# Inverse norms and inverse deviations as powers on GpSimd, in a two-block transformer kernel

### Which function is being tuned?

```python
def l2norm(t):
    return t / jnp.maximum(jnp.linalg.norm(t, axis=-1, keepdims=True), 1e-12)
def attn_layer(x, Wqkv, qs, ksc, Wo):
    ...                                   # q, k, v of 16 heads from x @ Wqkv
    q = l2norm(q) * qs
    k = l2norm(k) * ksc
    q = q * cos * scale + rotate_half(q) * sin * scale
    k = k * cos * inv + rotate_half(k) * sin * inv
    out = local_attention(q, k, v)        # softmax over the own and the previous window
    return out.transpose(0, 2, 1, 3).reshape(b, n, INNER) @ Wo
def ffn_layer(x, g, bln, W1, b1, W2, b2):
    mu = x.mean(-1, keepdims=True)
    var = ((x - mu) ** 2).mean(-1, keepdims=True)
    xn = (x - mu) / jnp.sqrt(var + 1e-05) * g + bln
    a, gate = jnp.split(xn @ W1 + b1, 2, -1)
    return a * jax.nn.gelu(gate, approximate=False) @ W2 + b2
for i in range(6):
    x = attn_layer(shift_tokens(x), ...) + x
    x = ffn_layer(shift_tokens(x), ...) + x
```

### What does the change do?

For each half of q and k, GpSimd takes the larger of the sum of squares and 1e-24 and raises it to the power of minus one half, one operation each, in place of VectorE's ten. For each layer norm, GpSimd forms the variance and raises it to minus one half, in place of VectorE's eight operations. The constant factors that the Newton steps left in their results go out of the rotary tables, the gains and two VectorE operations. GpSimd issues the new operations at the beats INVERSE_NORM and INVERSE_DEV; all other beats stay.

```diff
-NORM_STEPS = ((21, 24, 28, 30, 32, 34, 38, 44, 45, 47), (61, 65, 68, 70, 72, 73, 74, 76, 77, 78)), ((37, 39, 41, 45, 50, 55, 58, 60, 64, 66), (71, 77, 86, 91, 92, 94, 95, 97, 99, 100))
-DEV_STEPS = (182, 183, 184, 186, 188, 189, 190, 191), (173, 176, 179, 182, 184, 186, 188, 190)
 ADD = (12, 22, 56, 67), (28, 35, 47, 84)
+INVERSE_NORM = (13, 57), (29, 68)
+INVERSE_DEV = 182, 173
 SCALE_QK = (49, 52, 81, 85), (69, 73, 101, 104)
...
+            nc.gpsimd.memset(minus_half[:, :], -0.5).then_inc(cleared, 1)
...
+            def inverse_norm(l, t, h):
+
+                at = slice(HEADS * h, HEADS * h + HEADS)
+                pool.wait_ge(summed[t], 4 * l + 2 * h + 2)
+                nc.gpsimd.tensor_scalar(n2[t][:, at], n2[t][:, at], 1e-24, None, ALU.max).then_inc(guarded[t], 1)
+                pool.wait_ge(guarded[t], 2 * l + h + 1)
+                nc.gpsimd.tensor_tensor(rn[t][:, at], n2[t][:, at], minus_half[:, :], ALU.pow).then_inc(normed[t], 1)
+
+            def inverse_dev(n, t):
+
+                pool.wait_ge(csq_done[t], n + 1)
+                nc.gpsimd.tensor_scalar(var[t][:, :], var[t][:, :], 1.0 / DIM, EPS, ALU.mult, ALU.add).then_inc(spread[t], 1)
+                pool.wait_ge(spread[t], n + 1)
+                nc.gpsimd.tensor_tensor(rdev[t][:, :], var[t][:, :], minus_half[:, 0:1], ALU.pow).then_inc(deviated[t], 1)
...
             def scale_qk(l, t, j):
                 pool.wait_ge(added[t], 4 * l + j + 1)
-                pool.wait_ge(norm_ops[t], NORM_OPS * (2 * l + j // 2 + 1))
+                pool.wait_ge(normed[t], 2 * l + j // 2 + 1)
...
             def normal(n, t):
 
-                dve.wait_ge(dev_ops[t], DEV_OPS * (n + 1))
+                dve.wait_ge(deviated[t], n + 1)
...
             def sum_squares(l, t, j):
 
                 dve.wait_ge(squared[t], 4 * l + j + 1)
+                need(dve, normed[t], 2 * l + j // 2 - 1)
...
-                for h in range(2):
-                    if s in NORM_STEPS[t][h]:
-                        norm_step(l, t, h, NORM_STEPS[t][h].index(s))
...
-                if s in DEV_STEPS[t]:
-                    dev_step(l + 1, t, DEV_STEPS[t].index(s))
```

More of the change, by code:

```diff
@@ L37 @@
 EPS = 1e-5
[L38 to L46, removed]
 QK_SCALE = 8.0
@@ L131, in constants @@
     cos, sin = np.cos(freqs), np.sin(freqs) * sign
-    rotary = np.stack([cos * scale * QK_SCALE, sin * scale * QK_SCALE, cos / scale, sin / scale], 1) / NORM_MULTIPLE
+    rotary = np.stack([cos * scale * QK_SCALE, sin * scale * QK_SCALE, cos / scale, sin / scale], 1)
     rotary = rotary.astype(np.float32)
@@ L245, in both @@
             return [sb(f"{name}{t}", shape) for t in range(TILES)]
-        n2, rn, guess = both("n2", [PARTS, 2 * HEADS]), both("rn", [PARTS, 2 * HEADS]), both("guess", [PARTS, HEADS])
-        product = both("product", [PARTS, HEADS])
+        n2, rn = both("n2", [PARTS, 2 * HEADS]), both("rn", [PARTS, 2 * HEADS])
+        minus_half = sb("minus_half", [PARTS, HEADS])
         nm_high, nm_low = ([sb(f"{name}{t}", [PARTS, HEADS], BF16) for t in range(TILES)] for name in ("nm_high", "nm_low"))
@@ L251, in postln_kernel @@
         csq, xn, xg = both("csq", [PARTS, PARTS]), both("xn", [PARTS, PARTS]), both("xg", [PARTS, PARTS])
-        var, rdev, vguess = both("var", [PARTS, 1]), both("rdev", [PARTS, 1]), both("vguess", [PARTS, 1])
-        gains = sb("gains", [PARTS, LAYERS])
+        var, rdev = both("var", [PARTS, 1]), both("rdev", [PARTS, 1])
         gate, hid = both("gate", [PARTS, 3, PARTS]), both("hid", [PARTS, 3, PARTS])
@@ L262, in postln_kernel @@
         y_stored = sems("y_stored")
-        cleared, halves_ready, tables_ready, qb8_ready, gains_ready = sem("cleared"), sem("halves_ready"), sem("tables_ready"), sem("qb8_ready"), sem("gains_ready")
+        cleared, halves_ready, tables_ready, qb8_ready = sem("cleared"), sem("halves_ready"), sem("tables_ready"), sem("qb8_ready")
         proj1, v1_done, qk1_stored, v1_stored = sem("proj1"), sem("v1_done"), sem("qk1_stored"), sem("v1_stored")
@@ L276, in postln_kernel @@
         scored, maxed, high_done, low_done, shifted, exped, sums_done, pv_done, recip_done, ctx_ready = (sems(n) for n in ("scored", "maxed", "high_done", "low_done", "shifted", "exped", "sums_done", "pv_done", "recip_done", "ctx_ready"))
-        norm_ops = sems("norm_ops")
-        wo_done, ln_in, centred, csq_done, dev_ops, xn_done, xn_turned, xg_done = (
-            sems(n) for n in ("wo_done", "ln_in", "centred", "csq_done", "dev_ops", "xn_done", "xn_turned", "xg_done"))
+        guarded, normed = sems("guarded"), sems("normed")
+        wo_done, ln_in, centred, csq_done, spread, deviated, xn_done, xn_turned, xg_done = (
+            sems(n) for n in ("wo_done", "ln_in", "centred", "csq_done", "spread", "deviated", "xn_done", "xn_turned", "xg_done"))
         gates_done, factors_done, gelu_done, hid_done, w2_done, y_out = (sems(n) for n in ("gates_done", "factors_done", "gelu_done", "hid_done", "w2_done", "y_out"))
@@ L369, in _ @@
             last.then_inc(cleared, 1)
+            nc.gpsimd.memset(minus_half[:, :], -0.5).then_inc(cleared, 1)
+            pool.wait_ge(cleared, 2)
             pool.wait_ge(consts_in, 16 * 4)
@@ L379, in add @@
                 nc.gpsimd.tensor_tensor(qs[t][j], qs[t][j], qc[t][j % 2], ALU.add).then_inc(added[t], 1)
+            def inverse_norm(l, t, h):
[9 more added lines that the diff above has]
+                nc.gpsimd.tensor_tensor(rdev[t][:, :], var[t][:, :], minus_half[:, 0:1], ALU.pow).then_inc(deviated[t], 1)
+            for t in range(TILES):
+                inverse_dev(0, t)
             def scale_qk(l, t, j):
                 pool.wait_ge(added[t], 4 * l + j + 1)
-                pool.wait_ge(norm_ops[t], NORM_OPS * (2 * l + j // 2 + 1))
+                pool.wait_ge(normed[t], 2 * l + j // 2 + 1)
                 nc.gpsimd.tensor_tensor(heads(qs[t][j]), heads(qs[t][j]), rn[t][:, HALF_HEADS * j:HALF_HEADS * j + HALF_HEADS].unsqueeze(2)
@@ L389, in beat, with last_beats @@
                     add(l, t, ADD[t].index(s))
+                if s in INVERSE_NORM[t]:
+                    inverse_norm(l, t, INVERSE_NORM[t].index(s))
+                if s == INVERSE_DEV[t]:
+                    inverse_dev(l + 1, t)
                 if s in SCALE_QK[t]:
                     scale_qk(l, t, SCALE_QK[t].index(s))
-            over_beats(beat, lambda t, s: None)
+            def last_beats(t, s):
+                if s == INVERSE_DEV[t] - CENTRE[t]:
+                    inverse_dev(LAYERS + 1, t)
+            over_beats(beat, last_beats)
         @block.tensor
@@ L651, in square_dev @@
                 act.wait_ge(centred[t], n + 1)
-                need(act, dev_ops[t], DEV_OPS * n)
+                need(act, deviated[t], n)
                 nc.scalar.activation(csq[t][:, :], psC[t][:, 128:256], ACT.Square, accum_out=var[t][:, :]).then_inc(csq_done[t], 1)
@@ L741, in _ @@
             nc.vector.tensor_scalar(qb8[:, :], cols[:, QB:QB + PAIRS], HEAD ** -0.5, None, ALU.mult).then_inc(qb8_ready, 1)
-            nc.vector.tensor_scalar(gains[:, :], cols[:, LNG:LNG + LAYERS], 1.0 / UNHALVED[-1], None, ALU.mult).then_inc(gains_ready, 1)
             def store_v1(w):
@@ L812, in normal @@
                 else:
-                    nc.vector.tensor_scalar(yo[t][:, :], psC[t][:, 128:256], rdev[t][:, 0:1], 1.0 / UNHALVED[-1], ALU.mult, ALU.mult).then_inc(y_out[t], 1)
+                    nc.vector.tensor_scalar(yo[t][:, :], psC[t][:, 128:256], rdev[t][:, 0:1], None, ALU.mult).then_inc(y_out[t], 1)
             def first_x(t):
@@ L818, in first_x @@
                 lower, upper = halves(XS, 0, t)
[L819 to L824, removed]
+                nc.vector.tensor_copy(lower, psC[t][0:64, 256:384])
+                nc.vector.tensor_copy(upper, psC[t][64:128, 256:384]).then_inc(xs_ready[t], 1)
             for t in range(TILES):
@@ L829, in _ @@
             dve.wait_ge(tables_ready, LAYERS)
-            dve.wait_ge(gains_ready, 1)
             def rotate(l, t, j):
@@ L910, in gain @@
                 dve.wait_ge(xn_turned[t], l + 2)
-                nc.vector.tensor_scalar(xg[t][:, :], psC[t][:, 256:384], gains[:, l:l + 1], cols[:, LNB + l:LNB + l + 1], ALU.mult, ALU.add).then_inc(xg_done[t], 1)
+                nc.vector.tensor_scalar(xg[t][:, :], psC[t][:, 256:384], cols[:, LNG + l:LNG + l + 1], cols[:, LNB + l:LNB + l + 1], ALU.mult, ALU.add).then_inc(xg_done[t], 1)
             def hidden(l, t):
@@ L966, in last_beats @@
                     last.then_inc(ln_in[t], 1)
-                if s + CENTRE[t] in DEV_STEPS[t]:
-                    dev_step(LAYERS + 1, t, DEV_STEPS[t].index(s + CENTRE[t]))
                 if s == NORMAL[t] - CENTRE[t]:
```

### What did one profiled run look like?

How to read it: one execution, slowest core, us unless ns; L and a number is a source line. 1 busy time by engine, 2 the same in 40 slices (tenths; PEclk the granted TensorE clock), 3 DMA queues, 4 the chain that set the end, 5 groups by cost and what they waited for, 6 DMA issues and landing times.

```text
span 361.7 us, 7639 instructions; the slowest of 8 cores (357.8 to 361.7 us)
## 1 busy us (share of the span) xinstructions
PE 297.5 (82%) x2774; PEld 190.2 (53%) x2774; DVE 290.3 (80%) x834; ACT 181.3 (50%) x408; POOL 127.3 (35%) x112
## 2 busy tenths in 40 slices
PE   0999959679897888978989889889788897897952
PEld 0455533347664456744567454666445674456742
DVE  0486546999779997699986999977999779998744
ACT  0357732464643764536755348463375453665410
POOL 9180002565014652056430265502464215643000
PEclk9988996999999999999999999999999999999975
DMA  6995000035400465001662006530046000322000
GB/s 158 344 333 199 1 0 0 2 87 126 169 2 1 116 190 197 0 0 49 191 161 101 2 11 198 134 159 0 0 112 196 20 2 2 88 66 53 2 7 7
DMA packets 10692, 31.52 MB, mean 87 GB/s; under 512 B 2080, under 2 KB 2848, under 8 KB 9120
## 3 DMA queue, kind: packets, MB, share of 16 engines
q1 hardware_dynamic: 10656, 31.04, 28.7%
HBM read 19.89 MB, written 0.13 MB: 55 GB/s over the span
## 4 chain that ended last, share of the span: by engine, by line
DVE 51%; PE 31%; ACT 8%; issue 7%; DMA 2%; SPq 0%; DVEq 0%; ACTq 0%
DVE arena L839 7%; DVE n L847 6%; DVE arena L841 6%; DVE nm L873 3%; DVE rn L788 3%; PE psC L563 3%; DVE guess L862 3%; PE psT L500 3%; DVE guess L866 2%; ACT L694 2%; PE psC L578 2%; DVE nm_high L878 2%; PE psA L483 2%; DVE sums L888 2%; DMA arena<-qkw_dram 2%
## 5 line engine op out<-in xcount | busy, mean ns | idle before, releaser
L379 POOL TENSOR_TENSOR arena<-arena 128x512 f32<-128x512 f32 x48 | 60.9, 1268 | 140.1 <-DVE arena L841 140.0
L384 POOL TENSOR_TENSOR arena<-arena,rn 128x512 f32<-128x512 f32 x48 | 49.0, 1042 | 55.2 <-DVE rn L868 55.2
L500 PE MATMUL psT<-ident,arena 128*128 128x128 f32 x288 | 45.2, 280 | 15.3 <-POOL arena L384 11.0
L500 PEld LDWEIGHTS psT<-ident,arena 128*128 128x128 f32 x288 | 32.2, 141 | 32.9 <-POOL arena L384 18.3
L847 DVE TENSOR_REDUCE n<-arena 128x8 f32<-128x512 f32 x48 | 32.5, 678 | 6.9 <-ACT arena L668 6.9
L685 ACT COPY kT<-psT 64x512 f32<-64x512 f32 x48 | 27.9, 581 | 6.6 <-PE psT L500 6.1
L483 PE MATMUL psA<-wqkv,XS 128*128 128x512 f32 x48 | 27.5, 656 | 1.7 <-issue 1.0
L668 ACT ACTIVATE arena<-psB 128x512 f32<-128x512 f32 x24 | 14.4, 598 | 28.9 <-DVE n L847 27.8
L668 ACT ACTIVATE arena<-psA 128x512 f32<-128x512 f32 x24 | 14.3, 597 | 25.1 <-PE psA L483 25.0
L491 PE MATMUL psC<-wqkv,XS 128*128 128x512 f32 x48 | 25.8, 621 | 0.8 <-ACT arena L662 0.8
L677 ACT COPY arena<-psT 128x512 f32<-128x512 f32 x24 | 14.0, 585 | 24.2 <-PE psT L500 24.2
(11 more groups left out here) (118 smaller groups left out, 646.3 us busy)
## 6 DMA issues: line engine op xcount, KB each, us to landing
wqkv<-wqkv_dram SPq DMA_DIRECT2D x6, 1536.0 KB, 8.2
Vw<-arena SPq DMA_DIRECT2D x72, 128.0 KB, 2.4
rest<-rest_dram SPq DMA_DIRECT2D x6, 1045.0 KB, 6.7
Vw<-arena SPq DMA_DIRECT2D x24, 64.0 KB, 2.1
arena<-qkw_dram SPq DMA_DIRECT2D x1, 768.0 KB, 9.1
scales<-scales_dram SPq DMA_DIRECT2D x1, 768.0 KB, 10.1
arena<-vw_dram SPq DMA_DIRECT2D x1, 512.0 KB, 7.8
arena<-vb_dram SPq DMA_DIRECT2D x1, 512.0 KB, 10.1
```

The costliest lines, as they stand in the source:

```text
L379: nc.gpsimd.tensor_tensor(qs[t][j], qs[t][j], qc[t][j % 2], ALU.add).then_inc(added[t], 1)
L384: nc.gpsimd.tensor_tensor(heads(qs[t][j]), heads(qs[t][j]), rn[t][:, HALF_HEADS * j:HALF_HEADS * j + HALF_HEADS].unsqueeze(2) .to_broadcas ...
L500: mm = nc.tensor.transpose(bank[:, 128 * c:128 * c + 128], source[:, 128 * c:128 * c + 128], ident[:, :])
```

### How long did it take before?

| | before |
|---|---|
| device time, median of 3 executions | 362.73 us (361.53 to 363.63) |
| span of the profiled execution, slowest core (its device time is not listed apart) | 361.7 us |
| spans of the 8 cores | 357.8 to 361.7 us |
| TensorE matmuls busy | 297.5 us (82%), 2774 instructions |
| VectorE busy | 290.3 us (80%), 834 instructions |
| ScalarE busy | 181.3 us (50%), 408 instructions |
| GpSimd busy | 127.3 us (35%), 112 instructions |
| chain that ended last, by engine | VectorE 51%, TensorE 31%, ScalarE 8%, issue 7%, DMA 2% |

### Faster or slower?

New time over old: 1.052, so slower.

The changed kernel took 382.01 us (median of 4 executions, 380.85 to 382.14) against 362.46 us for the kernel before beside it: a ratio of 1.052, 95% interval 1.0495 to 1.0546, so it is slower by 19.6 us. All device times here are medians of executions in which neither half of the chip's cores ran slow at a lower clock; one execution, of the first experiment (361.19 us), did and is left out.

The account below looks back on a forecast made before the run. VectorE (51% of the chain) and TensorE, both nearly full, bound the layers, with TensorE binding next. Taking back 7 + 5 + 5 = 17 us gave about 346; it expected 347 us, between 334 and 370 with 8 chances in 10.

Parts of the forecast that it names:

- The relief of VectorE: In the six layers, at least 88 us of VectorE work removed (Newton steps, first guess, guard), until TensorE binds.
- TensorE's wait for the scaled q and k: Before the transposes of scaled q and k: 7 of 11.0 us idle taken back, as inverse norms come sooner.
- its wait for the normalised tile: Before the normalised tile's transpose: 5 of 9.1 us idle taken back, two dependent operations replacing eight.
- all else: Waits behind a crowded VectorE: 5 us taken back.
- The price of a power: On GpSimd, a 16-column power at about 1 us, four times a layer, held by GpSimd's idle time.
- The strongest way to the other side: GpSimd powers around 5 us delay second halves' transposes some 2 us per tile and layer: near 376 us; slower 0.29.
- The deviations: Layer norms: 5 us back before the normalised tile's transpose; a deviation may wait behind a 1.27 us GpSimd addition.

Follow-up runs that it names:

- the first experiment: The changed kernel with tile 1's second norm power moved from beat 68 to 74, behind the two scalings of tile 1's first half: 353.67 us, ratio 0.9753.

### Why was the prediction wrong?

It named 347 us, faster with a chance of 0.64, in a range of 334 to 370; the kernel took 382.01 us against 362.46 us.

**The main cause.** GpSimd works in program order, and a power of 128x16 takes 2.93 us there. In every layer the second power of tile 1 stands ahead of the two scalings of tile 1's first half, which do not need it. They wait 4.5 us: 1.3 for sums of squares not yet finished, 3.2 for the power and the operation that guards it against zero. Against the kernel before, the stretch from tile 0's last scalings to them grows from 9.9 to 13.5 us, TensorE sits idle for 3.6 us before the transposes that need them, and a layer takes 51.25 instead of 47.94 us; six layers of 3.3 us are 19.9 us, the loss. This was shown by moving that one power behind the two scalings: the kernel then took 353.67 us, 2.5% faster than the kernel before, with the same powers and the same GpSimd work of 213.4 us.

**The relief of VectorE: right, and undersized.** The prediction let VectorE lose at least 88 us and expected TensorE to bind next. The 88 us added up rows whose instructions overlap on VectorE: its groups add up to 325.5 us before and 237.1 after, 88 less, but its busy time, which counts an overlap once, fell by 68. It nearly left the chain of waits (51% to 11%). The prediction took back 17 us: 7 from TensorE's wait for the scaled q and k, 5 from its wait for the normalised tile, 5 from all else. With the norm powers replaced by a 0.21 us multiplication, which leaves the norms out, the kernel took 329.05 us, 33 us less than before. There the first wait fell from 11.0 to 1.7 us and the second from 9.1 to 3.7, near the terms, so about 19 us came from all else, where 5 were counted; 11.5 us of them are TensorE's busy time, 286.0 against 297.5 us. Its mean granted clock was 0.985 there against 0.966 before, which may be part of it; what shortened the busy time the runs don't split.

**The price of a power: the term that failed.** With no row for it, the sum allowed about 1 us, thirty times a multiplication's time per column, and let GpSimd's idle time hold four a layer at no cost. A power measured 2.93 us, so four a layer take 11.7 us instead of 4, and they were not hidden: the scalings queued behind one. Length alone cost 53 us (382.01 us, against 329.05 with the 0.21 us multiplication) in this order of the program. A straight line between these two lengths puts a 1 us power at about 344 us, near the forecast; that is an estimate, no run had it. With one power moved behind the two scalings, the same length leaves the kernel ahead at 353.67 us, so it is the length at that place that turned the sign.

**The strongest way to the other side: right in kind.** It had powers of about 5 us hold up the scalings behind them, 2 us in each tile and layer, and gave 376 us. The mechanism is the measured one, at 2.93 us already, but it was sought in the second halves of both tiles. Between tile 0's halves the stretch did not grow (7.73 to 7.82 us), and tile 1's second half came no later behind tile 0's (16.90 to 16.73 us); the first half of tile 1 did, behind a power that was not its own. The beats in the diff, which are places in GpSimd's program, would have told the order: tile 1's second guard and power stand at 68, the scalings of its first half at 69 and 73, and the last addition of its second half only at 84.

**The deviations: right alone, wrong beside the norm powers.** The prediction took 5 us back from the wait before the transpose of the normalised tile, and named an addition behind which a deviation might wait. With only the deviations as powers that wait fell from 9.1 to 6.4 us and the kernel by 3.7 us, to 358.83. In the changed kernel tile 1's deviation stands behind an addition and a 2.93 us power of tile 0, and that wait was 10.1 us; it stayed at 10.2 us with the one norm power moved.

### What carries over to other kernels?

Work moved to an engine with idle time costs what it delays there, not what it occupies: list what stands behind it in that engine's order and which of that did not depend on it. An operation without a row is best priced by a bound at which the sign turns, checked against the tightest place of the order, not the mean load. And once an engine works in order, try moving the long operation behind its independent neighbours before judging the idea; one number was worth 28 us here. Then look for the next operation that stands behind it: the deviation still did.

### What did the runs show of the hardware?

The power is long for its size: 128x16 took 2927 ns and 128x1 took 560 ns, against 213 ns for a 128x16 multiplication. From the two powers, (2927 - 560) / 15 = 158 ns a column is an estimate, against 1046 / 512 = 2 ns for the 128x512 scaling.

Small operations of VectorE sometimes end only when GpSimd's beside them do. VectorE in the kernel after, beside the two additions that GpSimd ran from 181.51 to 184.00 us:

```profile
181.73 1.07 DVE L849 CAST nm_high<-nm 128x8 bf16<-128x8 f32 x1
182.84 1.19 DVE L854 TENSOR_TENSOR nm_low<-nm,nm_high 128x8 bf16<-128x8 f32 x1
```

They end at 182.80 and 184.03 us, with the first and the second addition; the shortest such subtraction took 0.166 us. Its mean was 166 ns before, 422 ns after, and 168 ns with the short multiplication in place of the norm powers. The Trainium skill, "SBUF — State Buffer", section "SBUF: two separate sides", says that a GpSimd operation that reads SBUF and a VectorE operation with two SBUF inputs share a port pair which the one that starts first holds for its whole instruction. The subtraction, with two SBUF inputs, agrees with that; the rounding before it has one, and why it took 1.07 us no run shows. The stretching is not the cause of the loss: with one power moved the subtraction's mean was 394 ns, and the kernel was faster than before.
